# Routed experts with 192 channels laid out as 128 + 64, their weights split once on chip and copied per tile

## The diff under test

The 192 channels become 128 + 64. All experts' weights are brought to the chip during attention, for images 16 to 23, and split there once; each tile then copies its expert's split weights from one on-chip buffer to another by a transfer. The up product of the first 128 output channels uses five fp32r matmuls, since the remainder of the 64 rows is stacked under their rounded part; that of the last 64 output channels is plain fp32, the two halves of 128 rows going to different column halves of the array. In the down product the last 64 channels of the two halves use different row halves. TensorE reads `w_down` in place, at an address from a register that it loads for each tile. ScalarE also copies the unrounded rows and takes half of the results' eviction. The loop is unrolled.

The diff is cut: lines that are taken out stand in the functions above and are left out of it. In attention and routing (SyncE, ScalarE, VectorE):

```diff
+                if 16 <= s < 16 + E:
+                    sp.dma_start(up_raw[:, s - 16, :], w_up[s - 16, :, 0:256]).then_inc(experts_in, 16)
+                    sp.dma_start(experts_split[:, s - 16, 384:448].bitcast(F32), w_up[s - 16, :, 256:320]).then_inc(experts_in, 16)
+                    sp.dma_start(experts_split[0:64, s - 16, 576:SPLIT].bitcast(F32), w_up[s - 16, 0:64, 320:384]).then_inc(experts_in, 16)
+                    sp.dma_start(experts_split[64:128, s - 16, 448:SPLIT].bitcast(F32), w_down_in[s - 16, 64:128, 1, :]).then_inc(experts_in, 16)
+                    sp.dma_start(w_down[:, s - 16, :, :], w_down_in[s - 16, :, :, :]).then_inc(experts_in, 16)
...
             steps(act, step)
+            act.wait_ge(experts_in, 80 * E)
+            for e in range(0, E, 2):
+                act.activation(experts_split[:, e:e + 2, 0:256], up_raw[:, e:e + 2, :], ACT.Copy).then_inc(experts_rounded, 1)
             pad(act, range(1, E, 2))
...
             dve.tensor_copy(tile_i[:, 1, :], texp[0:1, :])
+            for e in range(0, E, 2):
+                dve.wait_ge(experts_rounded, e // 2 + 1)
+                dve.tensor_tensor(experts_split[:, e:e + 2, 256:384], up_raw[:, e:e + 2, 0:128], experts_split[:, e:e + 2, 0:128], ALU.subtract)
+                dve.tensor_tensor(experts_split[0:64, e:e + 2, 448:576], up_raw[0:64, e:e + 2, 128:256], experts_split[0:64, e:e + 2, 128:256], ALU.subtract)
```

Buffers, GpSimd and SyncE of the routed stage:

```diff
+        dest = [sb(f"dest{i}", [128, I], I32) for i in range(2 * R)]
+        xT = [sb(f"xT_x{i}", [128, 2 * SLOTS]) for i in range(2)]
+        xT_high = [sb(f"xT_high_x{i}", [128, 2 * SLOTS], F32R) for i in range(2)]
+        xT_low = [sb(f"xT_low_x{i}", [128, SLOTS], F32R) for i in range(2)]
+        relu = [sb(f"relu_x{i}", [128, SLOTS + 128]) for i in range(2)]
+        hT = [sb(f"hT_x{i}", [128, SLOTS + 128]) for i in range(2)]
...
+        tp = [pb(f"tp_x{i}", [128, 2 * SLOTS]) for i in range(2)]
+        hp = [pb(f"hp_x{i}", [128, 512]) for i in range(2)]
+        yp = [pb(f"yp_x{i}", [128, I, 512]) for i in range(2)]
+        w = [sb(f"w_x{i}", [128, SPLIT]) for i in range(R)]
...
+            for t in range(NT):
+                pool.wait_ge(dest_ready, t + 1)
+                pool.wait_ge(y_first, t + 1)
+                pool.wait_ge(y_second, t + 1)
                 for n in range(I):
+                    pool.indirect_dma_start(y_rows, bass.IndirectOffsetOnAxis(ap=dest[t % (2 * R)][:, n:n + 1], axis=0),
+                                            y[t % R][:, n, :], None).then_inc(y_st[t % R], 16)
...
+            for t in range(NT):
+                row = sp.value_load(tile_i[0:1, 0, t:t + 1], min_val=0, max_val=rows_max)
                 wait(sp, x_tr, t + 1 - R)
                 wait(sp, dest_ready, t + 1 - R)
+                sp.dma_start(x[t % R][:, :, :], slots[bass.ds(row, SLOTS), :].rearrange("(p i) c -> p i c", i=I)).then_inc(x_in[t % R], 16)
+                e = sp.value_load(tile_i[0:1, 1, t:t + 1], min_val=0, max_val=E - 1)
                 wait(sp, dn_mm, t + 1 - R)
+                sp.dma_start(w[t % R][:, :], experts_split[:, bass.ds(e, 1), :].rearrange("p o c -> p (o c)").bitcast(F32)).then_inc(w_in[t % R], 16)
```

TensorE of the routed stage:

```diff
+            expert = {}
+
+            def down_weights(t, rows, part):
+                return w_down[rows, bass.ds(expert[t], 1), part, :].rearrange("p o c -> p (o c)")
+
+            def transpose_x(t):
+                pe.wait_ge(x_in[t % R], 16 * (t // R + 1))
+                wait(pe, x_high, t - 1)
+                for n in range(I):
+                    pe.transpose(tp[t % 2][:, n * 128:(n + 1) * 128], x[t % R][:, n, 0:A], ident[:, :])
+                for n in range(I):
+                    last = pe.transpose(tp[t % 2][0:H, SLOTS + n * 128:SLOTS + (n + 1) * 128], x[t % R][:, n, A:CH], ident[:, :])
+                last.then_inc(x_tr, 1)
+
+            def up(t):
+                i = t % 2
+                pe.wait_ge(x_parts, t + 1)
+                wait(pe, sq_done, t - 1)
+                xa, xb, xl = xT_high[i][:, 0:SLOTS], xT_high[i][:, SLOTS:2 * SLOTS], xT_low[i][:, :]
+                pe.wait_ge(w_in[t % R], 16 * (t // R + 1))
+                a_high, b_high, a_low = (w[t % R][:, 128 * n:128 * n + 128].bitcast(F32R) for n in range(3))
+                b_low = w[t % R][0:H, 448:576].bitcast(F32R)
+                for n, (wp, xp) in enumerate(((a_high, xa), (a_low, xa), (a_high, xl), (b_high, xb), (b_low, xb[0:H, :]))):
+                    pe.matmul(hp[i][:, 0:SLOTS], wp, xp, start=(n == 0), stop=(n == 4))
+                for col, rows, first in ((384, slice(0, A), 0), (576, slice(0, H), SLOTS)):
                     for n in range(I):
+                        last = pe.matmul(hp[i][H * n:H * n + H, SLOTS:SLOTS + 128], w[t % R][rows, col:col + H],
+                                         xT[i][rows, first + n * 128:first + (n + 1) * 128], start=(first == 0), stop=(first > 0))
+                last.then_inc(up_mm, 1)
+
+            def down(t):
+                expert[t] = pe.value_load(tile_i[0:1, 1, t:t + 1], min_val=0, max_val=E - 1)
+                i = t % 2
+                pe.wait_ge(sq_done, t + 1)
+                wait(pe, y_first, t - 1)
+                wait(pe, y_second, t - 1)
+                for n in range(I):
+                    pe.matmul(yp[i][:, n, 0:CH], hT[i][:, n * 128:(n + 1) * 128], down_weights(t, slice(0, A), 0), start=True, stop=False)
+                pe.matmul(yp[i][:, 0, 0:CH], hT[i][0:H, SLOTS:SLOTS + 128], down_weights(t, slice(0, H), 1), start=False, stop=True)
+                last = pe.matmul(yp[i][:, 1, 0:CH], hT[i][H:128, SLOTS:SLOTS + 128], w[t % R][H:128, 448:SPLIT], start=False, stop=True)
+                last.then_inc(dn_mm, 1)
+                del expert[t]
+
+            pe.wait_ge(tp_set, 1)
+            for t in range(-2, NT):
+                if is_tile(t + 2):
+                    transpose_x(t + 2)
+                if is_tile(t + 1):
+                    up(t + 1)
+                if is_tile(t):
+                    down(t)
```

VectorE and ScalarE of the routed stage:

```diff
+            def take(t):
+                dve.wait_ge(dn_mm, t + 1)
+                wait(dve, y_st[t % R], 16 * I * (t // R))
+                dve.tensor_copy(y[t % R][:, 0, :], yp[t % 2][:, 0, 0:CH]).then_inc(y_first, 1)
+
+            for i in range(2):
+                last = dve.memset(tp[i][H:128, SLOTS:2 * SLOTS], 0.0)
+            last.then_inc(tp_set, 1)
+            for t in range(-2, NT + 1):
+                if is_tile(t - 1):
+                    take(t - 1)
+                if is_tile(t + 2):
+                    i = t % 2
                     dve.wait_ge(x_high, t + 3)
+                    dve.tensor_tensor(xT_low[i][:, :], xT[i][:, 0:SLOTS], xT_high[i][:, 0:SLOTS], ALU.subtract)
+                    dve.tensor_tensor(xT_high[i][H:128, SLOTS:2 * SLOTS], xT[i][0:H, SLOTS:2 * SLOTS],
+                                      xT_high[i][0:H, SLOTS:2 * SLOTS], ALU.subtract).then_inc(x_parts, 1)
+                    wait(dve, y_st[(t + 2) % R], 16 * I * ((t + 2) // R - 1))
+                    dve.scalar_tensor_tensor(dest[(t + 2) % (2 * R)][:, :], x[(t + 2) % R][:, :, CH + 1], texp[:, t + 2:t + 3],
+                                             x[(t + 2) % R][:, :, CH], ALU.not_equal, ALU.add).then_inc(dest_ready, 1)
+                if is_tile(t + 1):
+                    i = (t + 1) % 2
                     dve.wait_ge(relu_ev, t + 2)
                     wait(dve, dn_mm, t)
+                    dve.tensor_tensor(hT[i][:, :], relu[i][:, :], hp[i][:, 0:SLOTS + 128], ALU.mult).then_inc(sq_done, 1)
...
+            for t in range(-2, NT + 1):
+                if is_tile(t - 1):
+                    act.wait_ge(dn_mm, t)
+                    wait(act, y_st[(t - 1) % R], 16 * I * ((t - 1) // R))
+                    act.activation(y[(t - 1) % R][:, 1, :], yp[(t - 1) % 2][:, 1, 0:CH], ACT.Copy).then_inc(y_second, 1)
+                if is_tile(t + 2):
+                    i = t % 2
                     act.wait_ge(x_tr, t + 3)
                     wait(act, up_mm, t + 1)
+                    act.activation(xT[i][:, :], tp[i][:, :], ACT.Copy)
+                    act.activation(xT_high[i][:, :], tp[i][:, :], ACT.Copy).then_inc(x_high, 1)
+                if is_tile(t + 1):
+                    i = (t + 1) % 2
                     act.wait_ge(up_mm, t + 2)
                     wait(act, sq_done, t)
+                    act.activation(relu[i][:, :], hp[i][:, 0:SLOTS + 128], ACT.Relu).then_inc(relu_ev, 1)
```

More of the change, by code:

```diff
@@ L21 @@
 FULL = ROW + 2
+SPLIT = 640
 SEQ = CH + 2
@@ L232, in attention_and_routing @@
 def attention_and_routing(nc, seq, w_qkv, w_proj, b_proj, router_t, bias,
-                          h1_out, x2_out, slots, tile_i, texp, ident):
+                          h1_out, x2_out, slots, tile_i, texp, ident,
+                          w_up, w_down_in, w_down, experts_split):
     B = seq.shape[0]
@@ L349, in attention_and_routing @@
         ROUTE, PLACE = 7, 3
+        up_raw = sb("up_raw", [128, E, 256])
```

(96 more changed lines are left out.)

## What the kernel has to compute

```python
h = h + attn(_layernorm(h))                      # all in float32
x = _layernorm(h); xf = x.reshape(-1, 192)
shared = _mlp(x, w_fc_sh, w_proj_sh)             # square(relu(x @ wfc)) @ wproj
scores = _sigmoid(xf @ router_w.T)
_, idx = jax.lax.top_k(scores + balance_bias, 2)
...
h1 = jnp.square(jax.nn.relu(jnp.einsum('nc,ech->neh', xf, w1)))
y = jnp.einsum('neh,ehc->nec', h1, w2)
routed = jnp.einsum('nec,ne->nc', y, combine)
out = h + shared + routed
```

## Baseline

| what | value |
|---|---|
| median of 3 runs | 1833.09 us |
| the profiled execution, its own time | 1826.66 us |
| its span | 1825.0 us |
| TensorE busy (PE), loads of weights (PEld) | 1646.5 us (90%), 1535.2 us (84%) |
| VectorE, ScalarE, GpSimd busy | 1411.5, 1024.1, 976.0 us |
| mean granted TensorE clock | 0.965 of full speed |
| 1300 to 1500 us, inside the routed stage: PE, DVE, ACT, POOL busy | 200.00, 162.75, 101.18, 121.57 us |
| the same stretch: granted clock, DMA share, rate | 1.00, 0.77, 218 GB/s |
| each expert load `w_x` and row load `x_x` (122 of each) | 288.0 KB, 194.0 KB |

### Its profile

How to read it: one execution, slowest core, us unless ns; L and a number is a source line. 1 busy time by engine, 2 the same in 40 slices (tenths; PEclk the granted TensorE clock), 3 DMA queues, 4 the chain that set the end, 5 groups by cost and what they waited for, 6 DMA issues and landing times. The chain is left out here.

```text
span 1825.0 us, 52175 instructions
## 1 busy us (share of the span) xinstructions
PE 1646.5 (90%) x17620; PEld 1535.2 (84%) x17620; DVE 1411.5 (77%) x4209; ACT 1024.1 (56%) x1941; POOL 976.0 (53%) x1287
## 2 busy tenths in 40 slices
PE   3899999928999999999999999639999999969998
PEld 3899999927888888888888888539999999958887
DVE  3788888834888888888888888647888888838888
ACT  2344434406777777777777777314554555525554
POOL 1588777731466566666666565625666666631110
PEclk9999999969999999999999999769999999979999
DMA  7777777640222222222222222267777777759996
GB/s 176 242 247 269 248 214 267 225 113 22 65 85 86 84 83 84 84 84 83 86 84 83 83 86 81 78 136 215 218 218 217 220 219 219 219 162 291 291 294 223
DMA packets 176781, 295.86 MB, mean 162 GB/s; under 512 B 44269, under 2 KB 127642, under 8 KB 176492
## 3 DMA queue, kind: packets, MB, share of 16 engines
q1 hardware_dynamic: 137580, 219.47, 41.4%
q0 software_dynamic: 27040, 60.66, 10.2%
q10 hardware_dynamic: 12000, 13.59, 2.2%
HBM read 194.46 MB, written 99.16 MB: 161 GB/s over the span
## 5 line engine op out<-in xcount | busy, mean ns | idle before, releaser
L140 PE MATMUL emb_ps<-w_tok_parts,pat_high 121*128 121x384 f32 x1176 | 339.1, 362 | 37.2 <-DVE pat_low L172 37.1
L978 POOL DMA_INDIRECT y_rows_dram<-y_x,dest_i x244 | 234.3, 960 | 177.6 <-DVE y_x L1049 136.8
L503 POOL DMA_INDIRECT slots_dram<-x,posi x256 | 255.0, 996 | 130.8 <-issue 130.8
L142 PE MATMUL emb_ps<-w_tok_parts,pat_low 121*128 121x192 f32 x1176 | 295.9, 252 | 0.0
L220 ACT ACTIVATE pat_high<-pat 121x1536 fp32r<-121x1536 f32 x98 | 145.9, 1489 | 200.0 <-DMA pat<-patches 196.8
L140 PEld LDWEIGHTS emb_ps<-w_tok_parts,pat_high 121*128 121x128 f32 x1176 | 222.7, 189 | 38.5 <-issue 34.7
L142 PEld LDWEIGHTS emb_ps<-w_tok_parts,pat_low 121*128 121x128 f32 x1176 | 226.6, 193 | 0.0
L172 DVE TENSOR_TENSOR pat_low<-pat,pat_high 121x1536 fp32r<-121x1536 f32 x98 | 172.3, 1758 | 30.7 <-ACT pat_high L220 27.8
L197 POOL TENSOR_TENSOR vare_one<-mv_one,eps 128x1 f32<-128x1 f32 x98 | 127.6, 1302 | 96.7 <-DVE mv_one L166 96.7
L1038 PE MATMUL yp_x<-w_x,hT_x 96*128 96x192 f32 x976 | 178.8, 326 | 0.1
L1080 ACT ACTIVATE xT_high_x<-tp_x 96x512 fp32r<-96x512 f32 x122 | 72.5, 594 | 173.6 <-PE tp_x L1019 173.6
(11 more groups left out here) (221 smaller groups left out, 4606.2 us busy)
## 6 DMA issues: line engine op xcount, KB each, us to landing
pat<-patches SPq DMA_DIRECT2D x98, 726.0 KB
w_x<-w_experts SPq DMA_DIRECT2D x122, 288.0 KB
x_x<-slots_dram SPq DMA_DIRECT2D x122, 194.0 KB, 2.6
y_c<-y_rows_dram SPq DMA_DIRECT2D x38, 576.0 KB, 6.6
h_sb<-seq_dram SPq DMA_DIRECT2D x64, 194.0 KB, 2.5
x_c<-x_dram POOLq DMA_DIRECT2D x38, 288.0 KB, 6.1
hs_c<-h_dram SPq DMA_DIRECT2D x38, 288.0 KB, 4.3
out_dram<-hs_c ACTq DMA_DIRECT2D x38, 288.0 KB, 4.1
```

What stands on the lines that cost most here:

```text
L140: pe.matmul(ps[i][:, :, :].rearrange("p a c -> p (a c)"), high[i][:, t, :], w_parts[:, t, :, :].rearrange("p a c -> p (a c)"), start=(t == ...
L142: last = pe.matmul(ps[i][:, 0, :], low[i][:, t, :], w_parts[:, t, 0, :], start=False, stop=(t == kt - 1))
L503: pool.indirect_dma_start(slots, bass.IndirectOffsetOnAxis(ap=posi[i % 2][:, n, t:t + 1], axis=0), x2[i][:, t, 0:ROW], None).then_inc(sent ...
L978: pool.indirect_dma_start(y_rows, bass.IndirectOffsetOnAxis(ap=dest_i[c % R][:, n:n + 1], axis=0), y[c % R][:, n, :], None).then_inc(y_st[ ...
```

## Timing with the edit

Slower: a run takes 2.3% more time than it did.

| what | before | after |
|---|---|---|
| median | 1833.32 us (4 runs) | 1874.92 us (4 runs, 1869.03 to 1880.67) |
| ratio after to before | | 1.023, 95% interval 1.0196 to 1.0264 |
| profiled execution, own time | 1826.66 us | 1872.35 us |
| its span | 1825.0 us | 1870.7 us |
| PE, PEld busy | 1646.5, 1535.2 us | 1693.8, 1456.3 us |

The kernel became slower by 2.3%, and the 45.5 us that the routed stage grew by are the 45.7 us of the span. The first transpose of the stage starts within 1.2 us of where it did, so the work put in front of it costs nearly nothing.

What follows compares the result with a forecast made beforehand. TensorE was taken to bound the routed stage: 2.45 us of work plus 0.5 of exposed register load gives 2.95 us per tile against 3.16; over 122 tiles 26 us off 1833. Forecast 1806 us, range 1762 to 1856.

Steps and rivals of the forecast that it cites:

- That TensorE bounds and only the period counts: Routed stage: TensorE runs without a gap, 3.16 us per tile over 122 tiles, so only this period sets the time.
- The sum of 2.45 us for TensorE's work: TensorE per routed tile after the change: transposes, up and down products total 2.45 us if array halves overlap.
- sum without any overlap: TensorE per routed tile if column halves and row halves do not overlap: 3.18 us.
- The strips of attention: Attention's 48 records of 128 columns in 1.14 us, 0.024 each, taken as evidence that tiles of the array overlap.
- That halves of the array overlap: Routed stage: column halves take 0.42 us instead of 0.84, row halves 0.32 instead of 0.63.
- The register load, 0.5 us exposed: TensorE's register load ahead of each down product: half guessed hidden behind queued matmuls, adding 0.5 us per tile.
- The 0.99 us read from ScalarE's queue: Gap from one store's issue end to the next store needing a register-loaded address; basis for the load's cost on TensorE.
- The strongest way to the slower side: Routed stage: register load and addresses unhidden, halves overlapping only in part: 3.65 us per tile, 1893 us; slower had chance 0.18.
- 1868 us with a bare register load: Milder slower case in the routed stage: just TensorE's register load is unhidden, giving 1868 us.
- GpSimd and the transfers at about 2.5 us per tile: Routed stage's next limits: GpSimd scatters 2.52 us per tile, transfers about 2.5; about 2.65 us, 1771 us, if load hides.
- The work ahead of the stage: Added VectorE copies before the routed stage, 3 to 4 us, claimed to end before the stage's first load.

## Looking back

### Why the prediction was wrong

It forecast 1806 us, faster by 1.5%; the kernel took 1874.92 us, slower by 2.3% (ratio 1.023, 1.0196 to 1.0264).

**The main cause.** TensorE bounds the routed stage before and after, and a tile went from 3.16 to 3.48 us. The change saves TensorE 0.71 us of columns per tile (3.16 to about 2.45), but it also makes it change the shape in which the array is used (how many of its rows and columns a matmul takes) six times per tile, and each change stops it for 0.15 to 0.20 us: the next weight load waits until the last matmul is nearly through (0.09 us beyond the steady spacing), and then lies bare for 0.05 to 0.10 us instead of hiding behind a matmul. That is 1.03 us per tile, 3.48 - 2.45. The proof is by dose: with as many matmul records of as many columns, and only the order of some or the row count of some changed, 3, 4, 5, 6 and 7 changes of shape gave 2.98, 3.13, 3.33, 3.48 and 3.68 us per tile, and 1803, 1827, 1849, 1875 and 1899 us. The Trainium skill, in "TensorEngine Tiling (Array Packing)", Tiling Modes, Key Properties, says that "changing tiling mode (not just tile) drains the TensorE"; this case agrees, and prices it.

**That TensorE bounds and only the period counts: held.** 122 x 0.32 = 39 of the 45.7 us that the span grew by are the period.

**The sum of 2.45 us for TensorE's work: the step that failed.** "That is 2.45 us with overlap" took the overlap of tiles of the array from attention and put the way in and out of the tiled shapes at nothing, where it costs 1.03 us. Even the prediction's sum without any overlap, 3.18 us, lies below the measured 3.48. The columns themselves were sized well: a straight line through the five periods above reaches about 2.45 us at no change of shape. By parts, forecast and measured: transposes 0.49 and 0.39, five fp32r matmuls 0.59 and 0.98, column halves 0.42 and 0.73, full down records 0.63 and 0.85, row halves 0.32 and 0.53. The strips of attention, 48 records in 1.14 us, were a poor guide: all 48 have one shape and so need one entry, and here a tiled stretch has four records or one.

**That halves of the array overlap: held.** Two row halves start 0.01 us apart, and four pairs of column halves run in 0.59 us once they stand in one stretch. But the row halves gain nothing here: with them replaced by full matmuls, which gives up 0.32 us of overlap and takes two changes away, a tile took 3.46 us against 3.48.

**The register load, 0.5 us exposed: wrong, it is 0.** It takes 0.30 to 0.31 us on TensorE's sequencer, and its address operations 0.15 and 0.05 us more, all beside running matmuls and over 1 us before the down product starts. With the load taken out and a fixed expert read, the tile stayed at 3.48 us and the kernel took 1871.57 us. The 0.99 us read from ScalarE's queue do hold such a load, of 0.59 us, and 0.15 us of its register operations (0.47 to 0.68 us for the four loads there), but on a queue that had no other work to go on with. This error hid half of the other: 2.95 was forecast, 3.48 measured.

**The strongest way to the slower side named the wrong thing.** Its 1868 us with a bare register load came near the measured time, by a mechanism that isn't there.

**GpSimd and the transfers at about 2.5 us per tile: not reached.** GpSimd keeps 0.96 to 0.98 + 0.30 us per scatter and waits for results; the DMA share is 0.67 in the changed kernel, 2.3 us per tile. With the row halves moved beside the 64-row matmul and 128 rows in all column halves, three changes of shape and 2.98 us per tile, TensorE still bounds, with the DMA share at 0.75.

**The work ahead of the stage: held.** The stage's first transpose starts at 1214.3 us, before at 1213.1.

**What is left.** 45.7 - 39.3 = 6.4 us of the span lie at the start of the stage. Both kernels enter it at a granted clock of 0.50 of full speed, the 1.2 GHz level, after about 30 us without a weight load on TensorE. The kernel before is at 0.95 over 1220 to 1230 us; the changed one is at 0.50 until 1240, in which a tile takes 6.17 us. With one change of shape less per tile (128 rows in all column halves) the clock was 0.86 over 1220 to 1230, and that kernel was 26 us shorter in span where its tiles account for 18. With the register load alone removed, at the same six changes of shape, it was 0.52 there and 1.00 from 1230 on, 10 us earlier. So the late rise costs 6 to 9 us in the profiled execution, and the number of changes alone does not set it; whether they have a part in it wasn't settled, with one profile of each kernel.

### What to carry to other kernels

Count the changes of array shape in a step before counting the columns that tiling saves: at full clock each cost 0.15 to 0.20 us here, as much as a full-array fp32 record of 192 columns (0.16 us), so a short tiled stretch may not pay for its way in and out: the row halves, four records, saved 0.32 us of columns and cost 0.35. Put all work of one shape side by side, across iterations if need be, and use 128 rows with zeros where that avoids a shape of its own: the two edits took the kernel, with as many instructions, from 1.023 to 0.983 of the time before. An engine that reads "busy 200.00 of 200" may still take in no columns for nearly a third of the time (1.03 of 3.48 us here): compare start-to-start times of records with their spacing in steady state, and read the small "issue" brackets in front of weight loads.

### What the runs showed of the hardware

- A change of array shape (128x128, 64x128, 128x64, 64x64, by rows and columns) costs 0.09 us of drain and 0.05 (64 columns of weights) to 0.10 us (128 columns; 0.06 for the transposes) of bare load at a granted clock of 1.00. A change of rows from 128 to 64 at the same 64 columns counts like the others (0.145 us), and so does a single matmul of 64 rows and 128 columns with nothing beside it (0.34 us for its two changes).
- The transposes with 64 columns of weights behind those with 128 cost nothing extra: they start 0.11 us apart like the others, so they are no change of shape. The blocks of 96 rows and 96 columns in the kernel before show no such brackets either.
- A register load from on-chip memory by TensorE's sequencer took 0.30 us (median of 122, 0.30 to 0.49) and its address operation 0.15 us, both beside running matmuls.
- TensorE stayed at a granted clock of 0.50 from 1220 to 1240 us in the changed kernel though it was busy 10.00 of each 10 us; the kernel before was granted 0.95 in the first half of that.
